# Attention softmax of a hybrid block on eight cores: the exponential read head by head from the score banks, with a per-partition bias, in place of a subtraction and one exponential

## The diff under test

The maximum is taken negated and into one of two small buffers. VectorE's subtraction is gone. ScalarE reads the score banks itself, in eight instructions of 128 partitions x 128 columns, each with one column of the negated maxima as bias, and writes `ee`. TensorE's next scores into those banks wait for ScalarE's exponential and no longer for VectorE's difference.

```diff
@@ pe_attn, scores(g)
-        pe.wait_ge("ve_ee", g - 1)
+        pe.wait_ge("act_ee", g - 1)
@@ act_attn, exponent(g)
-        act.wait_ge("ve_ee", g + 1)
-        act.e.activation(out=C.ee, in_=C.ee,
-                         func=AF.Exp).then_inc(S["act_ee"], 1)
+        s = g % 2
+        ps = C.pair(2 * s).rearrange("p (r t k) -> p t r k", r=2, t=8)
+        ee = C.ee.rearrange("p t (r k) -> p t r k", r=2)
+        act.wait_ge("ve_mx", g + 1)
+        act.wait_ge("ve_aa", g)
+        for t in range(8):
+            f = act.e.activation(out=ee[:, t], in_=ps[:, t], func=AF.Exp,
+                                 bias=C.mx[s][:, t:t + 1])
+        f.then_inc(S["act_ee"], 1)
@@ ve_attn, maxima(g)
-        ve.e.tensor_reduce(out=C.mx, in_=ps, axis=AX.XY,
-                           op=ALU.max).then_inc(S["ve_mx"], 1)
-        ve.wait_ge("ve_mx", g + 1)
-        ve.wait_ge("ve_aa", g)
-        ve.e.tensor_tensor(
-            out=C.ee.rearrange("p t (r k) -> p t r k", r=2), in0=ps,
-            in1=C.mx.unsqueeze(2).unsqueeze(3)
-            .broadcast_to([128, 8, 2, 64]),
-            op=ALU.subtract).then_inc(S["ve_ee"], 1)
+        ve.wait_ge("act_ee", g - 1)
+        ve.e.tensor_reduce(out=C.mx[s], in_=ps, axis=AX.XY, op=ALU.max,
+                           negate=True).then_inc(S["ve_mx"], 1)
```

More of the change, by code:

```diff
@@ L65 @@
     "ve_al1", "ve_al2", "act_sign", "pe_w1", "act_gelu", "pe_w2", "act_w2", "ve_x",
-    "act_bq", "pe_qkv", "act_q", "ve_k", "ve_v", "pe_sc", "ve_mx", "ve_ee",
+    "act_bq", "pe_qkv", "act_q", "ve_k", "ve_v", "pe_sc", "ve_mx",
     "act_ee", "ve_sm", "ve_aa", "pe_vtok", "act_vtok", "pe_at", "act_at",
@@ L272, in attn_buffers @@
         self.vtok = [al([128, 8, 64], BF16) for _ in range(2)]
-        self.mx = al([128, 8], F32)
+        self.mx = [al([128, 8], F32) for _ in range(2)]
         self.sm = al([128, 8], F32)
```

## The program it belongs to

```python
# x: (8, 2048, 1024); layer norm, residual and the four sublayers
x = x + mamba(layernorm(x), ...)
x = x + ffn(layernorm(x), w1, b1, w2, b2)
x = x + attn(layernorm(x), Wq, bq, Wk, bk, Wv, bv, Wo, bo)
x = x + ffn(layernorm(x), w1, b1, w2, b2)

# attn, as called: proj() swaps the axes of (n, s, h, d) before the scores
Q, K, V = proj(Wq, bq), proj(Wk, bk), proj(Wv, bv)
scores = jnp.einsum('nqhd,nkhd->nhqk', Q, K) * scale
attn = jax.nn.softmax(scores, axis=-1)
out = jnp.einsum('nhql,nlhd->nqhd', attn, V)
out = out.reshape(n, s, e)
x_att = jnp.einsum('nse,fe->nsf', out, Wo) + bo
```

## Baseline

| | before |
|---|---|
| median of the runs | 2931.84 us |
| the profiled execution, its own time | 2929.52 us |
| its span on the slowest core | 2927.6 us |
| TensorE matmul busy over the span | 82% |
| VectorE busy | 64% |
| ScalarE busy | 61% |
| granted TensorE clock, mean of that core | 0.926 |
| first and last start of the difference, L2278 | 2099.8 and 2439.3 us |

### One profiled run, no edit

How to read it: one execution, slowest core, us unless ns; L and a number is a source line. 1 busy time by engine, 2 the same in 40 slices (tenths; PEclk the granted TensorE clock), 3 DMA queues, 4 the chain that set the end, 5 groups by cost and what they waited for, 6 DMA issues and landing times.

```text
span 2927.6 us, 48150 instructions; the slowest of 8 cores (2894.1 to 2927.6 us)
## 1 busy us (share of the span) xinstructions
PE 2392.9 (82%) x16340; PEld 1127.5 (39%) x16340; DVE 1875.4 (64%) x1903; ACT 1786.8 (61%) x2520; POOL 1379.8 (47%) x716
## 2 busy tenths in 40 slices
PE   6655887688867888686766999989878887999999
PEld 2222333233322333232222444434556563444444
DVE  3476999899998999999996554330367673300000
ACT  2465997689866898677771753753244434743643
POOL 1355998689976899787872100200172135100000
PEclk8877998899988999798877999999989998999999
DMA  7546333443344455341115676232101112222224
GB/s 189 159 104 88 84 91 87 136 123 85 82 115 110 127 107 99 80 120 43 44 38 184 209 237 198 72 119 76 39 16 38 30 52 76 70 79 73 79 90 148
DMA packets 129422, 292.35 MB, mean 100 GB/s; under 512 B 16576, under 2 KB 25216, under 8 KB 126736
## 3 DMA queue, kind: packets, MB, share of 16 engines
q1 hardware_dynamic: 125152, 254.37, 28.8%
q0 software_dynamic: 4032, 34.90, 8.0%
HBM read 295.74 MB, written 57.90 MB: 121 GB/s over the span
## 4 chain that ended last, share of the span: by engine, by line
PE 51%; DVE 17%; ACT 14%; issue 11%; DMA 6%; POOL 1%; SPq 1%; DVEq 0%; ACTq 0%; POOLq 0%
PE ps L2004 15%; PE ps L2021 14%; DVE X L1495 11%; ACT AR L1350 8%; PE ps L2083 5%; PE ps L1188 3%; PE ps L1080 3%; ACT L1350 2%; PE ps L1164 1%; PE ps L2155 1%; DMA AR<-ip_bf 1%; PE ps L1065 1%; DMA AR<-w2c 1%; PE ps L1134 1%; ACT L1334 1%
## 5 line engine op out<-in xcount | busy, mean ns | idle before, releaser
L1495 DVE TENSOR_TENSOR_SCAN X<-AR,ps 128x512 bf16<-128x512 f32 x1024 | 1201.1, 1243 | 73.2 <-PE ps L1164 59.0
L971 POOL TENSOR_TENSOR AR<-X 128x2048 bf16<-128x2048 bf16 x256 | 1040.3, 4064 | 56.4 <-DVE X L1495 56.3
L1350 ACT ACTIVATE AR<-AR 128x512 f32<-128x512 f32 x1024 | 652.3, 711 | 17.1 <-DVE X L1495 16.3
L2004 PE MATMUL ps<-AR 128*128 128x512 bf16 x2048 | 448.0, 380 | 13.5 <-ACT AR L1865 13.5
L2021 PE MATMUL ps<-AR 128*128 128x512 bf16 x2048 | 444.9, 380 | 10.1 <-ACT AR L1865 10.1
L1164 PE MATMUL ps<-AR 64*128 64x128 bf16 x4096 | 214.8, 228 | 289.4 <-DVE X L1495 275.5
L1865 ACT ACTIVATE AR<-AR 128x1024 bf16<-128x1024 bf16 x256 | 258.9, 1047 | 158.0 <-DMA AR<-w1c 82.9
L1966 DVE TENSOR_TENSOR X<-AR,X 128x512 f32<-128x512 f32 x64 | 43.3, 692 | 476.6 <-ACT AR L1906 476.2
L1080 PE MATMUL ps<-X,AR 128*128 128x512 bf16 x1024 | 274.7, 415 | 48.9 <-DMA AR<-ip_bf 24.3
L1164 PEld LDWEIGHTS ps<-AR 64*128 64x128 bf16 x4096 | 130.0, 98 | 470.5 <-issue 470.3
L1188 PE MATMUL ps<-AR 128*128 128x512 bf16 x1024 | 304.6, 426 | 5.7 <-POOL AR L971 5.7
(11 more groups left out here) (142 smaller groups left out, 2521.7 us busy)
## 6 DMA issues: line engine op xcount, KB each, us to landing
AR<-w SPq DMA_DIRECT2D x64, 512.0 KB, 5.6
AR<-w1c SPq DMA_DIRECT2D x128, 256.0 KB, 2.7
AR<-w2c SPq DMA_DIRECT2D x128, 256.0 KB, 3.8
AR<-ip_bf SPq DMA_DIRECT2D x112, 256.0 KB, 4.4
AR<-x_fm SPq DMA_DIRECT2D x80, 256.0 KB, 4.9
AR<-op_bf SPq DMA_DIRECT2D x32, 512.0 KB, 5.6
AR<-cdg SPq DMA_DIRECT2D x48, 256.0 KB, 3.5
X<-ip_pk SPq DMA_DIRECT2D x16, 512.0 KB, 6.5
```

What stands on the lines that cost most here:

```text
L971: gp.e.tensor_tensor(out=flat(C.hc[J % 2]).rearrange("p (k e) -> p k e", k=2), in0=C.hh[J % 4], in1=C.cbc[q % 2][:, 2 * j:2 * j + 2, :], o ...
L1350: act.e.activation(out=C.dec[P % 4][:, n, :], in_=C.dtt[s % 2], func=AF.Exp, scale=C.av[:, c, 2 * p + n:2 * p + n + 1]).then_inc(S["act_ex ...
L1495: f = ve.e.tensor_tensor_scan(out=C.hh[J % 4][:, P % 2, n * TQ:(n + 1) * TQ], data0=C.dec[P % 4][:, n, :], data1=b[:, :, n], initial=0.0 i ...
L2004: i = pe.e.matmul(pairs[m][:, ch * 512:ch * 512 + 512], C.wu[n % NW][:, k, :], xn[ch][:, k, :], start=(k == 0), stop=(k == 7))
```

## Timing with the edit

The edit saved 0.81% of the run time.

The changed kernel took 2905.75 us (median of 4 runs, 2903.96 to 2909.11) against 2930.77 us before (now 4 runs). The ratio is 0.9919, with a 95% interval of 0.99 to 0.9939; that is 25 us or 0.8% less, where about 11 us less had been forecast (2921 us). On a second chip the changed kernel took 2901.5 us against 2924.77, ratio 0.9918 (0.9889 to 0.9947).

What follows compares the result with a forecast made beforehand. The prediction took TensorE's matmuls to bound the steady attention stage, with at most some 4 of 40 us to win. 17 us less from TensorE's waits and 6 us more from ScalarE gave about 11 us less: 2921 us, range 2900 to 2940.

Steps and rivals of the forecast that it cites:

- TensorE bounds the steady stage and some of its idle time is VectorE's: Steady attention stage: TensorE busy 36.1 of 40 us, so at most some 4 can be won; it waits 1.40 us for VectorE.
- 24 groups with projections, half of them won in full at 1.4 us each, 17 us: Groups carrying projections: the 1.4 us wait falls on TensorE's path in perhaps half of some 24, 17 us less.
- ScalarE's price, 2.6 us for eight exponentials: Softmax on ScalarE: eight exponentials near 320 ns each make 2.6 us against 1.05 for one, 1.5 us more a group.
- 6 us lost where banks behind the longer exponential are emptied later: In some 8 groups the longer exponential delays ScalarE's emptying of banks behind it by about 0.7 us, 6 us more.
- the bare chains: Groups without projections, and the end, where softmax stands alone: 1.4 us saved against 1.5 added is nothing.
- The way to the other side, all of ScalarE's extra time on the path (2980 us): ScalarE's copies stand behind the exponential; the whole extra 1.5 us shows in all 32 groups, nothing comes back: 2980 us.

## Review

### Why the direction was right and the size half of what was measured

The main cause of the gain is VectorE's time. In each group VectorE has a segment between the last bias addition for one group and the first for the next (sum, inverse, scaling, maximum and, before, the difference). TensorE needs those additions to get its projection banks back, and in a group full of projections its own matmuls cover about 4 us of the segment. That figure comes from three kernels, as segment less wait, 3.96 us in each: 5.36 - 1.40 us before, 5.29 - 1.33 with 1.22 us of idle work put back on VectorE, 4.75 - 0.79 with 0.69 us of it. The change cut the segment from 5.36 to 3.97 us, and TensorE's waits for VectorE over the attention stage fell from 41.3 to 21.8 us. With the 1.22 us put back, work which nobody read and for which nobody waited, the waits were back at 40.8 us and the attention stage at 337.5 us, against 317.6 changed and 339.9 before: 19.9 of the 22.3 us.

Point by point:

- **TensorE bounds the steady stage and some of its idle time is VectorE's: right.** TensorE rose from 36.1 to 38.5 busy us in 40, and its wait of 1.40 us ahead of the last projection matmuls of a group went to nothing.
- **24 groups with projections, half of them won in full at 1.4 us each, 17 us: about right, in part by luck.** VectorE's time was worth 19.9 us. Projection matmuls stood in 28 groups. TensorE waited for the additions 17 times before and 5 times after, 12 fewer as forecast, and 18.8 us less (25.0 to 6.2). But only some of these waits were of 1.4 us: they ran from 0.5 to 4.5 us and averaged 1.5, and more of the time was ahead of V's transposes (14.8 us) than ahead of projections (10.2 us), which the forecast had looked at.
- **ScalarE's price, 2.6 us for eight exponentials: somewhat too high, and two errors in it nearly cancelled.** The forecast took 320 ns for each, from a line through two other sizes, and eight times that. One took 385 ns, and the eight overlap, so they took 2.18 us together.
- **6 us lost where banks behind the longer exponential are emptied later, and nothing won from its earlier start: this term failed.** TensorE's waits for ScalarE stayed where they were, 10.2 us before and 10.8 after. The price itself was real: with VectorE's time put back and ScalarE made to start as late as before, the eight instructions raised those waits from 10.2 to 19.0 us, and the stage was 342.6 us, 2.7 more than before. The earlier start gave it back: without that wait the waits were 11.2 us and the stage 337.5. The forecast had set the start against the length only in the bare chains, and counted the length alone elsewhere. One exponential in place of eight took another 4.0 us off the waits for ScalarE and 3.7 off the stage.
- **Left out: TensorE's clock.** With VectorE's time put back and nobody waiting for it, the stage was still 2.4 us shorter than before. That lies in TensorE's busy time (281.3 us before, 276.1 with the work put back, 277.1 changed, on core 0), at a mean granted clock of 0.94, 0.95 and 0.95 in the stage, and not in its waits. The clock moved both ways in the changed kernel: 0.88 to 0.84 in the first five intervals between maxima, where TensorE's busy time rose from 40.5 to 43.3 us, and 0.88 to 0.97 in the next five, where it fell from 46.5 to 41.3. One core of eight kept 0.88 in those next five and took 57.1 us for them in place of 50.3, 4.3 of the difference in TensorE's busy time; a second profile showed the same, on the same core.
- **The way to the other side, all of ScalarE's extra time on the path (2980 us): did not come.** Even with all of VectorE's time and the wait put back, the profiled execution took 2929.7 us. In that kernel ScalarE still sat idle before the exponential in 18 of the 32 groups, in 16 of those for 3.1 to 5.4 us.

The sum, then: 17 and minus 6 were forecast, 11 in all. The stage shows 19.9 from VectorE, nothing lost on ScalarE's side, and the last 2.4 in TensorE's busy time, 22.3 in all. The remaining 2 to 3 us of the whole time's 25 lie outside the stage or in which core was the slowest, and no run took them apart. Why one core kept the lower clock was not tried, and no run set the clock by hand. It is not needed for the cost of VectorE's work: one core of the kernel with that work and ScalarE's wait for it had a clock of 0.97 in the second five intervals and took 55.9 us for them, against 50.3 in the changed kernel at the same clock.

### What to carry to other kernels

Where a busy engine hands its buffers to a second one that works in order, measure the second engine's whole segment between two hand-overs and what the first can do meanwhile. Here that was about 4 us, and what VectorE's segment had beyond it came back in full as a wait in the groups looked at, and nearly as much when it was spent at another place of the segment. The changed kernel stands at 3.97 us, so a further cut should bring nothing more in these groups; that is an estimate from these figures, and no run made the segment shorter. A longer instruction on an engine that waited for the shortened one starts earlier by what was cut: set the earlier start against the length everywhere, not in chosen places only. And to see whether an engine's time or its position in the chain matters, put the same time back with nobody waiting for it.

### What the runs showed of the hardware

- Short exponentials from PSUM with a per-partition bias overlap: 128 columns took 385 ns each, and eight took 2.18 us, so by these means they follow each other at (2.18 - 0.385) / 7 = 0.256 us; most starts in the trace lie 0.25 us apart. The Trainium skill (ScalarE: Activation LUTs, What ACT_TABLE_LOAD costs) puts one such instruction at about 280 ns plus 0.833 ns per column, an estimate of 387 ns for 128 columns, and the trace agrees at 385. The Trainium skill (ScalarE: Activation LUTs, What ACT_TABLE_LOAD costs) has back-to-back ones overlap by about 93 ns, by which an estimate for eight is 387 + 7 x 294 ns = 2.44 us; here the overlap was about 129 ns, and the measurement decides.
- In five intervals between maxima, beside the next layer norm's pieces, extra VectorE work of 0, 0.69 and 1.22 us gave 50.3, 58.3 and 57.1 us, at granted clocks of 0.97, 0.91 and 0.91 on core 0: a step, in which the clock has a part. Core 5 had 0.88 there in both profiles of the changed kernel, the other seven cores 0.97.
- VectorE's scaling (128x1024, fp32 in and bf16 out) took 1.23 us with GpSimd idle (the last row) and up to 2.94 us beside GpSimd's multiplications of the layer norm, in the rows of the changed kernel. It is not so at every meeting: the scaling at 2158.89 overlapped two GpSimd instructions for 1.1 us and took 1.22 us.

```profile
2148.88 2.40 POOL L1647 TENSOR_TENSOR AR<-AR 128x512 bf16<-128x512 f32 x1
2148.92 2.94 DVE L2293 TENSOR_TENSOR AR<-AR 128x1024 bf16<-128x1024 f32 x1 [0.17 <-DVE AR L2290]
...
2157.08 2.41 POOL L1647 TENSOR_TENSOR AR<-AR 128x512 bf16<-128x512 f32 x1
...
2158.89 1.22 DVE L2293 TENSOR_TENSOR AR<-AR 128x1024 bf16<-128x1024 f32 x1 [0.17 <-DVE AR L2290]
...
2159.63 1.62 POOL L1623 TENSOR_TENSOR AR<-X 128x512 f32<-128x512 f32 x1
...
2171.66 1.23 DVE L2293 TENSOR_TENSOR AR<-AR 128x1024 bf16<-128x1024 f32 x1 [0.17 <-DVE AR L2290]
```
